# Edge records per chunk, one-compare selectors, and graph attention over pairs of row tiles

## The chip, the cores and the metric

One core of a Trainium2 chip. The time is device microseconds of one execution of the whole program. TensorE is called PE, VectorE DVE, ScalarE ACT, GpSimd POOL, SyncE SP, as in the profile.

## The reference

x is 4096 x 128. adj is 4096 x 4096, fp32, non-negative, sparse: row i has few entries outside the diagonal, and early rows have more of them than late ones.

```python
def conv(x, a, W, b):                        # three layers
    ax = a @ x
    h = ax + (1 + eps) * ax
    for i in range(3): h = relu(h @ W[i].T + b[i])
    return h
x = layernorm(x + concat(conv(x, adj, W1, b1), conv(x2, adj, W2, b2)) @ Wm.T + bm)

def gat_head(h, adj, W, a):                  # adj without its diagonal
    hW = h @ W
    hp, hm = (adj > 0) @ hW, (adj < 0) @ hW
    e = leaky_relu(concat(hp, hm) @ a)       # one score per node
    att = softmax(where(adj > 0, e[None, :], -9e15), axis=1)
    return att * adj @ hW
support = mean of three heads
out = de * gru(adj @ h, h, edge weights) + dn * gru(support, h, node weights)
x = layernorm(x + out)                       # de, dn: diagonal of adj
```

## The kernel before

The rows of adj form 32 tiles of 128 rows. The program runs in stages.

- **Adjacency product** (L980 to L982): adj times x and x2, on PE, with ACT and DVE splitting the operands. On the way PE, DVE and ACT keep marks of the non-zero entries.
- **Tables** (POOL, L652 to L676): constants, among them the index ramps `iota_e` and `pos_of`. POOL raises `tables_ok` at their end, and PE starts packing the marks after it.
- **Lists** (DVE L1418 to L1557): the columns are handled in eight chunks `c` of four row tiles (chunk 0: tiles 1 to 3). DVE finds up to K places of non-zeros per row (`scan`, `decode`, `sort`; K is 32 in chunk 0, otherwise 16). `place(c)` gives each row its interval of edge positions within the tile. A tile's edges fill GROUPS[t] groups of 128 edges: 11, 9, 7, 7, 6, 6, four of 5, ten of 4, eleven of 3; 139 in all. `selector(c, t)` writes R, rows x edges, that is 1 where an edge belongs to a row: `inside = iota_e < end` (L1509), then `(iota_e >= start) * inside` (L1513), into one of two buffers `r_buf[t % 2]`. SP stores it to `r_dram` (L477 to L479), and PE multiplies it with the row's record (L1034), which brings each edge its row, its slot and its neighbour. `edges(c, t)` (L1516 to L1539) reads that from PSUM in ten small operations: `row_of`, `slot_of`, `source` (the neighbour's index) and `adj_at` (the address of its adj entry). Then POOL gathers the adj entries (L677 to L680), a group per DMA. The order on DVE is selector(t), edges(t-1). A selector waits for the store of the tile before last's buffer, in the form `r_out >= 16 * (t - 1)`.
- **MLP, merge, layernorm, near scores, attention of tile 0**.
- **Gathered attention** of tiles 1 to 31 (POOL L707 to L713, ACT L907 to L927, PE L1294 to L1320, DVE L1672 to L1749). Per tile t: POOL gathers the neighbours' rows `h` (128 values and three scores) into `he_all`, a group per indirect DMA (L712); `one_hots` (L1676) writes, per group, which row each edge belongs to; `scores_in_slots` (L1686, L1689) spreads the scores over the slots; PE sums them per row (L1315, "slots"); `row_values` (L1692 to L1714) takes maximum, exponent (ACT L919) and reciprocal of the sum and splits these six values into three bf16 parts; PE spreads them back to edges (L1304, "ref"); `edge_weights` (L1716 to L1737) makes the softmax weight of each edge (exponent on ACT, L912) and the column for adj @ h; ACT multiplies the one-hots by the weights (L904); PE adds up the products (L1135) in `bank[4 + t % 2]`, ACT copies them out (L927) and SP stores them. 
- **GRU cells, last layernorm.**

The order of a step s of the attention is written out on each engine:

```python
# DVE:  one_hots(s + 1); edge_weights(s - 1); scores_in_slots(s + 1); row_values(s)
# PE:   ref(s - 1); slots(s); products(s - 2)
# ACT:  exp, first half of rows (s - 1); exp below (s); second half (s - 1); copy out (s - 2)
```

POOL gathers seven tiles ahead: tile t waits until the products of tile t - 7 are done (`rw_used >= FIRST[t - AHEAD + 1]`, L709). `rw` has 16 buffers for weighted rows, `rt` 32 for one-hots.

Of the kernel before, what the change touches and what calls it, by code (L numbers as in the profile page):

```python
# [13 lines left out]
U32 = mybir.dt.uint32  # L14
ALU = mybir.AluOpType
# [3 lines left out]
P = 128  # L19
N = 4096  # L20
# [29 lines left out]
AHEAD = 7  # L50


def he_places():

    at, places = 0, []
    for t in range(T):
        if at + GROUPS[t] > HE_SLOTS:
            at = 0
        places.append(at)
        at += GROUPS[t]  # L60
    for t in range(T):
        for u in range(max(0, t - AHEAD + 1), t):
            a, b = (set(range(places[x], places[x] + GROUPS[x])) for x in (t, u))
            assert not a & b, (t, u)
    return places
# [3 lines left out]
PIECES = [(t, g, min(g + n, GROUPS[t])) for t in range(1, T) for n in [(14, 7)[CHUNK_K[t // 4] == 32]] for g in range(0, GROUPS[t], n)]  # L69
# [12 lines left out]
def build(nc, a_tiles, adj_flat, xx, x_nat, diag, eps, w_t, w_b, wm_t, bm, gat_w, gat_wt, gat_a,  # L82
# [9 lines left out]
    with ctx:  # L92
# [102 lines left out]
        take = pieces_of(ring, 0, 4096 - NGR)  # L195
        ltri = take(P // 2, BF16)
        iota_e, pos_of, cap_of = take(MOST * P), take(MOST), take(T)
# [6 lines left out]
        ends = take(4)  # L204
        cnt_bf = take(2, BF16)
        is_slot, both = take(224), take(238)
        key_of, address = take(14), take(14)
        take = pieces_of(low, 0, 4096)
        r_buf = [take(MOST * P // 2, BF16) for _ in range(2)]
        inside = take(MOST * P // 2, BF16)  # L210
# [51 lines left out]
        masked_e = [pen[:, :, :].rearrange("p t n -> p (t n)").bitcast(F32)[:, a:b] for a, b in ((1056, 1920), (0, 1056))]  # L262
# [4 lines left out]
        in_slots, below = take(96).rearrange("p (h k) -> p h k", h=HEADS), take(96).rearrange("p (h k) -> p h k", h=HEADS)  # L267
        row6 = take(6)
        row6_rest = take(6)
        row6_parts = [take(9, BF16).rearrange("p (a c) -> p a c", a=3) for _ in range(2)]  # L270
        den3, no_slot = take(3), take(32)
        hit_sb = acc[:, :, :].rearrange("p h n -> p (h n)")
        ref6 = take(6 * MOST).rearrange("p (g c) -> p g c", c=6)
        edge_w = take(3 * MOST).rearrange("p (g h) -> p g h", h=HEADS)
        edge_wa = [take(3 * MOST).rearrange("p (g h) -> p g h", h=HEADS) for _ in range(2)]
# [40 lines left out]
        r_out = sem("r_out")  # L316
        rec_mm = sem("rec_mm")
# [141 lines left out]
        def _(sp):  # L459
# [17 lines left out]
            for t in range(1, T):  # L477
                sp.wait_ge(r_ok, t)
                sp.dma_start(r_dram[:, FIRST[t] * P:FIRST[t + 1] * P], r_buf[t % 2][:, 0:GROUPS[t] * P]).then_inc(r_out, 16)  # L479
            sp.wait_ge(lists_ok, 1)  # L480
            sp.wait_ge(r_out, 16 * (T - 1))
# [135 lines left out]
        def _(pool):  # L617
# [47 lines left out]
            nc.gpsimd.iota(pos_of, pattern=[[P, MOST]], base=0, channel_multiplier=1, allow_small_or_imprecise_dtypes=True)  # L665
# [11 lines left out]
            for t in range(1, T):  # L677
                pool.wait_ge(idx_ok, t)
                for q in range(FIRST[t], FIRST[t + 1]):
                    pool.indirect_dma_start(edge_a[:, q:q + 1], None, adj_flat, bass.IndirectOffsetOnAxis(ap=adj_at[:, q:q + 1], axis=0)).then_inc(ea_in, 16)  # L680
# [20 lines left out]
            with pool.Else():  # L701
# [5 lines left out]
                for t in range(1, T):  # L707
                    if t > AHEAD:
                        pool.wait_ge(rw_used, FIRST[t - AHEAD + 1])  # L709
                    for g in range(GROUPS[t]):  # L710
                        q = FIRST[t] + g
                        pool.indirect_dma_start(he_all[:, HE_AT[t] + g, :], None, h_dram[0:T].rearrange("t p c -> (t p) c"),  # L712
                                                bass.IndirectOffsetOnAxis(ap=source[:, q:q + 1], axis=0)).then_inc(he_in[t % 8], 16)  # L713
# [4 lines left out]
        def _(act):  # L718
# [36 lines left out]
            for c in range(NCH):  # L755
# [118 lines left out]
            def gathered_attention():  # L874
# [21 lines left out]
                def heads_rows(t, first, end):  # L896
                    for g in range(first, end):
                        q = FIRST[t] + g
# [4 lines left out]
                        for h in range(HEADS):  # L903
                            ins = nc.scalar.activation(rw[q % RW_SLOTS][:, h, :], rt[q % RT_SLOTS], ACT.Copy, scale=edge_wa[t % 2][:, g, h:h + 1])  # L904
                        ins.then_inc(rw_heads, 1)

                for s in range(1, T + 2):  # L907
                    if 1 <= s - 1 < T:
                        t = s - 1
                        half = GROUPS[t] // 2  # L910
                        act.wait_ge(arg_ok, t)
                        nc.scalar.activation(edge_w[:, 0:GROUPS[t], :], edge_w[:, 0:GROUPS[t], :], ACT.Exp).then_inc(exp_ok, 1)  # L912
                        act.wait_ge(wa_ok, t)
                        act.wait_ge(rt_ok, FIRST[t + 1])
                        heads_rows(t, 0, half)
                    if s < T:
                        K = CHUNK_K[s // 4]
                        act.wait_ge(below_ok, s)
                        nc.scalar.activation(below[:, :, 0:K], below[:, :, 0:K], ACT.Exp).then_inc(belowexp_ok, 1)  # L919
                    if 1 <= s - 1 < T:  # L920
                        heads_rows(t, half, GROUPS[t])
                    if 1 <= s - 2 < T:
                        t = s - 2
                        if t >= 2:
                            act.wait_ge(tile_stored[t % 2], 16 * (t // 2))
                        act.wait_ge(rw_used, FIRST[t + 1])
                        nc.scalar.activation(agg_out_sb[t % 2].rearrange("p h n -> p (h n)"), bank[4 + t % 2][:, :], ACT.Copy).then_inc(tile_out, 1)  # L927
# [32 lines left out]
        def _(pe):  # L960
# [61 lines left out]
            def records(c):  # L1022

                K = CHUNK_K[c]
                W = 2 * K + 3
                pe.wait_ge(rec_ok, c + 1)
                for n, (t, first, end) in enumerate(PIECES):
                    if t in chunk_tiles(c):
                        pe.wait_ge(r_ok, t)
                        if n >= 2:  # L1030
                            pe.wait_ge(rec_read, n - 1)
                        for g in range(first, end):
                            o = (g - first) * W
                            mm = nc.tensor.matmul(bank[5 + n % 2][:, o:o + W], r_buf[t % 2][:, g * P:(g + 1) * P], rec(c)[:, t - chunk_tiles(c)[0], :],  # L1034
                                                  start=(g == first), stop=True, skip_group_check=True)
                        mm.then_inc(rec_mm, 1)
# [90 lines left out]
            def products(t):  # L1127
# [3 lines left out]
                for g in range(GROUPS[t]):  # L1131
# [3 lines left out]
                    nc.tensor.matmul(bank[4 + t % 2][:, :], he_all[:, HE_AT[t] + g, 0:P], rw[q % RW_SLOTS].rearrange("p h n -> p (h n)"),  # L1135
# [140 lines left out]
            def gathered_attention():  # L1276
# [17 lines left out]
                for s in range(1, T + 2):  # L1294
                    if 1 <= s - 1 < T:
                        t = s - 1
                        if t > 2:
                            pe.wait_ge(ref_read, t - 2)
# [790 lines left out]
```

## Time and profile before

| | us |
|---|---|
| three runs | 1294.5, 1300.72, 1304.18 (median 1300.72) |
| the profiled execution | 1297.66 |
| its span | 1295.7 |

| engine | busy us | share | instructions |
|---|---|---|---|
| PE | 886.2 | 68% | 3847 |
| DVE | 901.5 | 70% | 3187 |
| ACT | 620.9 | 48% | 1321 |
| POOL | 317.8 | 25% | 386 |

| stage | from to, us |
|---|---|
| adjacency product | 0 to 372 |
| tables and lists | 372 to 680 |
| MLP to attention of tile 0 | 678 to 897 |
| gathered attention, tiles 1 to 31 | 897 to 1146 |
| GRU, layernorm | 1146 to 1296 |

An engine counts as busy while it executes; waits, branches and the issue of DMAs do not count. The granted TensorE clock is given as a share of full speed; its mean was 0.818. The two levels are 1.2 and 2.4 GHz.

### The profile page before, as it was taken

To read this page: it belongs to the slowest core of one execution; us is meant where nothing else is said; L and a number is where in the kernel's file an instruction comes from. 1 tells how busy PE (TensorE), PEld (TensorE's weight loads), DVE (VectorE), ACT (ScalarE), POOL (GpSimd) and SP (SyncE) were. 2 spreads that over 40 slices of the span, in tenths; PEclk is the share of its full clock that TensorE was granted. 3 is DMA by queue.
4 is the path that set the end of the run, shared out by engine and by line. 5 is a ranking of instruction groups with operands and counts; after the bars stand their busy time and mean duration, and the time that the engine had idled before them with its cause. 6 is when DMAs were issued, how large, how long until landed. Compare 5 with 4: busy or idle time off the path is not lost.

```text
span 1295.7 us, 16460 instructions
## 1 busy us (share of the span) xinstructions
PE 886.2 (68%) x3847; PEld 561.5 (43%) x3847; DVE 901.5 (70%) x3187; ACT 620.9 (48%) x1321; POOL 317.8 (25%) x386
## 2 busy tenths in 40 slices
PE   8999999999952121122219985097798786669884
PEld 6877777787740010000004673044444343324331
DVE  5776776776759887888870331867778777727878
ACT  7888888889850000000006310184677665533331
POOL 2000000000030465544351000977154534100000
PEclk9999999999985555555559977598699888879997
DMA  7777777777720000000002093434033322252542
GB/s 230 236 231 221 239 231 220 238 232 225 233 80 1 28 25 20 13 17 12 13 20 67 20 160 45 146 74 91 13 72 70 70 68 62 52 179 95 181 160 68
DMA packets 102805, 144.33 MB, mean 111 GB/s; under 512 B 17488, under 2 KB 75360, under 8 KB 102608
## 3 DMA queue, kind: packets, MB, share of 16 engines
q1 hardware_dynamic: 93424, 133.38, 34.4%
q0 software_dynamic: 9312, 10.21, 4.4%
q8 instruction: 22, 0.36, 0.1%
q14 instruction: 47, 0.39, 0.1%
HBM read 122.64 MB, written 20.91 MB: 111 GB/s over the span
## 4 chain that ended last, share of the span: by engine, by line
PE 41%; DVE 38%; DMA 8%; issue 6%; ACT 4%; SPq 1%; POOL 1%; DVEq 0%; ACTq 0%; POOLq 0%
PE bank L980 8%; PE bank L982 7%; PE bank L981 7%; DMA codes<-rden_dram 3%; PE bank L1054 3%; DVE low L1429 3%; DMA ring<-a_tiles 2%; DVE high L1737 2%; DVE low L1426 2%; PE bank L1135 2%; PE bank L1125 2%; DVE low L1513 2%; DVE weights L1642 2%; PE bank L1288 2%; DVE ring L1676 2%
## 5 line engine op out<-in xcount | busy, mean ns | idle before, releaser
L980 PE MATMUL bank<-a_parts,x_parts 128*128 128x512 f32 x512 | 203.9, 398 | 5.4 <-DVE a_parts L1400 5.0
L981 PE MATMUL bank<-a_parts,x_parts 128*128 128x512 f32 x512 | 200.3, 391 | 0.0
L982 PE MATMUL bank<-a_parts,x_parts 128*128 128x512 f32 x512 | 200.3, 391 | 0.0
L712 POOL DMA_INDIRECT codes<-h_dram,e_sc x139 | 162.8, 1171 | 145.2 <-PE bank L1135 98.5
L1400 DVE TENSOR_TENSOR a_parts<-ring,a_parts 128x512 fp32r<-128x512 f32 x256 | 165.5, 688 | 39.2 <-ACT a_parts L733 36.0
L680 POOL DMA_INDIRECT e_sc<-adj_flat,ring x139 | 135.2, 973 | 165.9 <-DVEq L1539 123.2
L733 ACT ACTIVATE a_parts<-ring 128x512 fp32r<-128x512 f32 x256 | 147.3, 623 | 36.1 <-DMA ring<-a_tiles 31.4
L1135 PE MATMUL bank<-high,codes 128*128 128x512 f32 x278 | 146.9, 680 | 0.3 <-ACT high L904 0.3
L904 ACT ACTIVATE high<-ring,v 128x128 f32<-128x128 f32 x417 | 128.0, 387 | 14.3 <-DVE v L1733 13.4
L735 ACT ACTIVATE codes<-ring 128x1024 f32 (+1 forms) x128 | 133.5, 1043 | 0.0
L761 ACT ACTIVATE ring<-bank 128x512 bf16<-128x512 f32 x32 | 19.0, 597 | 228.6 <-PE bank L999 228.6
L980 PEld LDWEIGHTS bank<-a_parts,x_parts 128*128 128x128 f32 x512 | 96.6, 189 | 36.8 <-DVE a_parts L1400 16.3
L982 PEld LDWEIGHTS bank<-a_parts,x_parts 128*128 128x128 f32 x512 | 96.5, 189 | 20.7
L981 PEld LDWEIGHTS bank<-a_parts,x_parts 128*128 128x128 f32 x512 | 96.7, 189 | 18.9
L1034 PE MATMUL bank<-ring,low 128*128 128x35 bf16 (+1 forms) x139 | 10.5, 206 | 121.1 <-DVE low L1513 71.5
L652 POOL MEMSET v<- 128x1024 bf16 x1 | 1.0, 951 | 362.8 <-PE bank L982 362.8
L1135 PEld LDWEIGHTS bank<-high,codes 128*128 128x128 f32 x278 | 57.9, 219 | 65.3 <-issue 54.4
L1396 DVE TENSOR_TENSOR x_parts<-low,x_parts 128x256 fp32r<-128x256 f32 x128 | 54.1, 423 | 44.1 <-ACT x_parts L729 43.2
L767 ACT ACTIVATE high<-bank,wb_sb 128x512 f32<-128x512 f32 x48 | 33.0, 687 | 83.2 <-PE bank L1054 83.2
L1405 DVE TENSOR_TENSOR low<-low,codes 128x512 int32<-128x512 int32 x64 | 44.3, 693 | 24.7 <-ACT codes L735 24.7
L1034 PEld LDWEIGHTS bank<-ring,low 128*128 128x128 bf16 x139 | 7.0, 112 | 125.6 <-DVE low L1513 72.3
L1020 PE MATMUL bank<-ring 128*128 128x4 bf16 (+1 forms) x8 | 1.5, 187 | 85.3 <-DVE ring L1485 85.3
(229 smaller groups left out, 1528.9 us busy)
## 6 DMA issues: line engine op xcount, KB each, us to landing
ring<-a_tiles SPq DMA_DIRECT2D x128, 512.0 KB, 4.3
low<-xx SPq DMA_DIRECT2D x128, 128.0 KB, 3.4
agg_dram<-codes SPq DMA_DIRECT2D x32, 256.0 KB, 2.4
codes<-agg_dram SPq DMA_DIRECT2D x8, 768.0 KB, 7.0
codes<-rden_dram SPq DMA_DIRECT2D x8, 768.0 KB, 8.7
codes<-r_dram SPq DMA_DIRECT2D x1, 4448.0 KB, 20.5
h_dram<-low SPq DMA_DIRECT2D x14, 256.0 KB, 7.9
e_sc<-adj_flat,ring POOLq DMA_INDIRECT x139, 2.4
```

The costliest lines, as they stand in the source:

```text
L680: pool.indirect_dma_start(edge_a[:, q:q + 1], None, adj_flat, bass.IndirectOffsetOnAxis(ap=adj_at[:, q:q + 1], axis=0)).then_inc(ea_in, 16)
L712: pool.indirect_dma_start(he_all[:, HE_AT[t] + g, :], None, h_dram[0:T].rearrange("t p c -> (t p) c"), bass.IndirectOffsetOnAxis(ap=source ...
L733: nc.scalar.activation(a_parts[(2 * k + u) % 4][:, 0, :], a_slot[k % 4][:, u * CH:(u + 1) * CH], ACT.Copy).then_inc(a_high, 1)
L735: nc.scalar.activation(signs[:, bass.ds(n + k, 1), :].rearrange("p r n -> p (r n)"), a_slot[k % 4], ACT.Sign).then_inc(a_signed, 1)
L904: ins = nc.scalar.activation(rw[q % RW_SLOTS][:, h, :], rt[q % RT_SLOTS], ACT.Copy, scale=edge_wa[t % 2][:, g, h:h + 1])
L980: nc.tensor.matmul(o, x_low_part, a_high_part, start=False, stop=True, skip_group_check=True)
L981: nc.tensor.matmul(o, x_high_part, a_low_part, start=False, stop=True, skip_group_check=True)
L982: mm = nc.tensor.matmul(o, x_high_part, a_high_part, start=False, stop=True, skip_group_check=True)
L1135: nc.tensor.matmul(bank[4 + t % 2][:, :], he_all[:, HE_AT[t] + g, 0:P], rw[q % RW_SLOTS].rearrange("p h n -> p (h n)"), start=(g == 0), st ...
L1396: nc.vector.tensor_tensor(x_parts[:, k % 2, 1, :], x_slot[k % 2], x_parts[:, k % 2, 0, :], ALU.subtract).then_inc(x_parted, 1)
L1400: nc.vector.tensor_tensor(a[:, 1, :], a_slot[k % 4][:, u * CH:(u + 1) * CH], a[:, 0, :], ALU.subtract).then_inc(a_parted, 1)
L1405: nc.vector.tensor_tensor(code_bits.rearrange("p (t n) -> p t n", t=2), code_bits.rearrange("p (t n) -> p t n", t=2), codes[:, bass.ds(C * ...
```

## The change

Four things change.

- **Batches.** The attention runs over 17 batches: tiles 1, 2, 3 alone, then pairs (4, 5) to (30, 31), of 11, 9, 7, 13, 11, 10, 9, 8, 8, 8, 8, 7, 6, 6, 6, 6, 6 groups. Each operation that ran per tile runs per batch, twice as wide, except that the subtraction of the maximum and the masking of empty slots run per tile. `AHEAD` is 4 batches. On DVE `edge_weights(s - 1)` comes ahead of `one_hots(s + 1)`.
- **Selectors.** A row's interval is the set of positions e with (e - middle)^2 below a bound. ACT computes the square (two buffers of 6 groups), DVE compares it in one operation. `place` has three small operations more, for the middle and the bound.
- **Records.** `selectors(c)` writes the four selectors of a chunk one after the other, then `edges(c)` reads all four tiles' records in one pass of nine operations (in chunk 0 a pass per tile). PE adds the two parts of a record in PSUM with two matmuls in place of one matmul and a DVE addition. The store semaphore is split by buffer. The gathers of adj entries start per chunk.
- **Tables.** POOL writes `pos_of` and a new `tile_base` for all 139 groups, a ramp and a fill per tile.

The core of the diff:

```diff
-AHEAD = 7
+AHEAD = 4
+SUB = 6
+BATCHES = [[1], [2], [3]] + [[t, t + 1] for t in range(4, T, 2)]
...
-            nc.gpsimd.iota(pos_of, pattern=[[P, MOST]], base=0, channel_multiplier=1, allow_small_or_imprecise_dtypes=True)
+            for t in range(1, T):
+                nc.gpsimd.iota(pos_of[:, FIRST[t]:FIRST[t + 1]], pattern=[[P, GROUPS[t]]], base=0, channel_multiplier=1, allow_small_or_imprecise_dtypes=True)
+                nc.gpsimd.memset(tile_base[:, FIRST[t]:FIRST[t + 1]], float(t * P * N - 1))
...
-                for t in range(1, T):
-                    if t > AHEAD:
-                        pool.wait_ge(rw_used, FIRST[t - AHEAD + 1])
+                for b in range(NBATCH):
+                    if b >= AHEAD:
+                        pool.wait_ge(rw_used, START[b - AHEAD + 1])
...
+            pack_out(0)
+            for c in range(NCH):
+                if c + 1 < NCH:
+                    pack_out(c + 1)
+                act.wait_ge(mid_ok, c + 1)
+                for n, (t, first, end) in enumerate(SUBS):
+                    if t in chunk_tiles(c):
+                        if n >= 2:
+                            act.wait_ge(r_ok, n - 1)
+                        i = t - chunk_tiles(c)[0]
+                        nc.scalar.activation(square[n % 2][:, 0:(end - first) * P], iota_e[:, first * P:end * P], ACT.Square,
+                                             bias=minus_mid[:, i:i + 1]).then_inc(square_ok, 1)
...
+                            for g in range(GROUPS[t]):
+                                o = (FIRST[t] + g - FIRST[tiles[0]]) * (K + 2)
+                                r = r_buf[t % 2][:, g * P:(g + 1) * P]
+                                nc.tensor.matmul(bank[5 + n % 2][:, o:o + K + 2], r, whole, start=(o == 0), stop=True, skip_group_check=True)
+                                mm = nc.tensor.matmul(bank[5 + n % 2][:, o:o + K + 1], r, rest, start=False, stop=True, skip_group_check=True)
...
+            def selectors(c):
+
+                for n, (t, first, end) in enumerate(SUBS):
+                    if t in chunk_tiles(c):
+                        i = t - chunk_tiles(c)[0]
+                        if first == 0 and t > 2:
+                            dve.wait_ge(rows_mm, t - 2)
+                            dve.wait_ge(r_out[t % 2], 16 * ((t - 1) // 2))
+                        dve.wait_ge(square_ok, n + 1)
+                        nc.vector.tensor_scalar(r_buf[t % 2][:, first * P:end * P], square[n % 2][:, 0:(end - first) * P], half_sq[:, i:i + 1], None,
+                                                ALU.is_lt).then_inc(r_ok, 1)
...
-                tiles = list(chunk_tiles(c))
-                for i, t in enumerate(tiles):
-                    selector(c, t)
-                    if i:
-                        edges(c, t - 1)
-                edges(c, tiles[-1])
+                selectors(c)
+                edges(c)
...
-                for s in range(1, T + 1):
-                    if s + 1 < T:
+                for s in range(NBATCH + 1):
+                    if 0 <= s - 1 < NBATCH:
+                        edge_weights(s - 1)
+                    if s + 1 < NBATCH:
                         one_hots(s + 1)
-                    if 1 <= s - 1 < T:
-                        edge_weights(s - 1)
-                    if s + 1 < T:
                         scores_in_slots(s + 1)
-                    if s < T:
+                    if s < NBATCH:
                         row_values(s)
```

## Rows read from the trace of the kernel before

**Rows 1.** Page, part 2: busy tenths in 40 slices of the span (32.4 us each)

```profile
DVE  5776776776759887888870331867778777727878
...
PEclk9999999999985555555559977598699888879997
```

**Rows 2.** Timeline, chunk 0 of the lists: start us, us, engine, line, operation

```profile
421.77 0.16 DVE L1494 COPY ring<-bank 128x3 f32<-128x3 f32 x1
...
443.84 0.34 DVE L1443 CAST low<-low 128x192 int32<-128x192 f32 x1
```

**Rows 3.** Timeline, chunk 6 of the lists; in brackets idle time before and its releaser

```profile
639.91 0.17 DVE L1494 COPY ring<-bank 128x4 f32<-128x4 f32 x1
...
642.24 9.13 SPq L479 DMA_DIRECT2D r_dram<-low  x4
...
644.01 0.62 DVE L1513 SCALAR_TENSOR_TENSOR low<-ring,low 128x384 bf16<-128x384 f32 x1 [1.34 <-DMA r_dram<-low]
...
647.73 0.15 DVE L1528 TENSOR_SCALAR e_nat<-bank 128x3 f32<-128x3 f32 x1
...
649.59 0.17 DVE L1538 TENSOR_SCALAR ring<-ring 128x3 int32<-128x3 f32 x1
...
655.42 0.23 DVE L1443 CAST low<-low 128x128 int32<-128x128 f32 x1
```

**Rows 4.** Timeline, chunk 2 of the lists

```profile
507.21 0.88 DVE L1513 SCALAR_TENSOR_TENSOR low<-ring,low 128x640 bf16<-128x640 f32 x1 [3.72 <-DMA r_dram<-low]
```

**Rows 5.** Window, late attention: length; PE, PEld, DVE, ACT, POOL busy (instructions); clock; DMA

```profile
1055.00:1142.00 87.00, 61.27 (x201) 29.30 (x199) 66.12 (x355) 49.54 (x163) 22.66 (x24) 0.86 0.25 59
```

**Rows 6.** Timeline, attention over two tiles of three groups

```profile
1113.43 0.17 DVE L1713 CAST v<-v 128x6 bf16<-128x6 f32 x1
...
1114.61 2.81 PE L1135 MATMUL bank<-high,codes 128*128 128x512 f32 x6
...
1120.45 0.22 PE L1304 MATMUL bank<-v,codes 128*128 128x18 bf16 x3 [3.03 <-DVEq L1714]
...
1120.57 0.84 PE L1315 MATMUL bank<-codes,ring 128*128 128x48 f32 x6
...
1121.25 4.50 PE L1135 MATMUL bank<-high,codes 128*128 128x512 f32 x6
...
1122.68 0.85 DVE L1737 TENSOR_SCALAR high<-weights,e_nat,e_sc 128x128 f32<-128x128 f32 x3
...
1126.70 0.17 DVE L1713 CAST v<-v 128x6 bf16<-128x6 f32 x1
1127.04 0.68 DVE L1676 TENSOR_SCALAR ring<-weights,e_nat 128x128 f32<-128x128 f32 x3 [0.16 <-DVE v L1713]
```

**Rows 7.** Waits of POOL, and line L712, in the attention

```profile
POOL codes L712 <- PE bank L1135: 98.5, 24, 30.5
...
L712 POOL DMA_INDIRECT codes<-h_dram,e_sc x88: 938/944/1143, 935.2 to 1106.9; - x88
...
DMA to landing us min/median/max: 2.5/2.9/4.0
```

**Rows 8.** Timeline, POOL between the adjacency product and the lists

```profile
374.92 0.66 POOL L662 MEMSET ring<- 128x1 f32 x18
...
376.89 0.16 POOL L665 IOTA ring<- 128x11 f32 x1
```

**Rows 9.** Groups by form, DVE, lists: busy us, mean ns, idle before

```profile
L1513 DVE SCALAR_TENSOR_TENSOR low<-ring,low 128x384 bf16<-128x384 f32 x11 | 6.8, 619 | 4.4 <-DMA r_dram<-low 4.1
...
L1509 DVE TENSOR_SCALAR low<-ring 128x384 bf16<-128x384 f32 x11 | 4.6, 419 | 1.0 <-DVE ring L1538 0.9
```

**Rows 10.** Groups by form, ACT, whole span

```profile
L761 ACT ACTIVATE ring<-bank 128x512 bf16<-128x512 f32 x32 | 19.0, 597 | 228.6 <-PE bank L999 228.6
```

**Rows 11.** Timeline, gathers of POOL before and in the attention

```profile
811.62 23.81 POOL L712 DMA_INDIRECT codes<-h_dram,e_sc  x1 [0.30 <-issue]
...
935.20 0.94 POOL L712 DMA_INDIRECT codes<-h_dram,e_sc  x1 [30.49 <-PE bank L1135]
```

More of the change, by code:

```diff
@@ L14 @@
 U32 = mybir.dt.uint32
+U16 = mybir.dt.uint16
 ALU = mybir.AluOpType
@@ L49, with subs_upto @@
 RT_SLOTS = 32
[L50 removed]
+AHEAD = 4
+SUB = 6
+BATCHES = [[1], [2], [3]] + [[t, t + 1] for t in range(4, T, 2)]
+NBATCH = len(BATCHES)
+SIZE = [sum(GROUPS[t] for t in b) for b in BATCHES]
+START = [FIRST[b[0]] for b in BATCHES] + [NGR]
 def he_places():
     at, places = 0, []
[L56 to L57 removed]
+    for n in SIZE:
+        if at + n > HE_SLOTS:
             at = 0
         places.append(at)
[L60 to L64, printed above, removed]
+        at += n
+    for b in range(NBATCH):
+        for u in range(max(0, b - AHEAD + 1), b):
+            x, y = (set(range(places[k], places[k] + SIZE[k])) for k in (b, u))
+            assert not x & y, (b, u)
     return places
 HE_AT = he_places()
[L69 removed]
+PIECES = [(0, [1]), (0, [2]), (0, [3])] + [(c, list(range(4 * c, 4 * c + 4))) for c in range(1, NCH)]
+SUBS = [(t, g, min(g + SUB, GROUPS[t])) for t in range(1, T) for g in range(0, GROUPS[t], SUB)]
+def subs_upto(t):
+    return len([x for x in SUBS if x[0] <= t])
 def chunk_tiles(c):
@@ L315, in build @@
         r_ok = sem("r_ok")
-        r_out = sem("r_out")
-        rec_mm = sem("rec_mm")
+        mid_ok = sem("mid_ok")
+        square_ok = sem("square_ok")
+        rows_mm = sem("rows_mm")
+        r_out = [sem(f"r_out{i}") for i in range(2)]
         rec_read = sem("rec_read")
@@ L753, in _, with pack_out @@
             sums_out(NBLK - 1)
-            for c in range(NCH):
+            def pack_out(c):
                 if c:
@@ L903, in heads_rows @@
                         for h in range(HEADS):
-                            ins = nc.scalar.activation(rw[q % RW_SLOTS][:, h, :], rt[q % RT_SLOTS], ACT.Copy, scale=edge_wa[t % 2][:, g, h:h + 1])
+                            ins = nc.scalar.activation(rw[q % RW_SLOTS][:, h, :], rt[q % RT_SLOTS], ACT.Copy, scale=edge_wa[b % 2][:, g, h:h + 1])
                         ins.then_inc(rw_heads, 1)
-                for s in range(1, T + 2):
-                    if 1 <= s - 1 < T:
[L909 to L915, printed above, removed]
-                    if s < T:
[L917 to L927, printed above, removed]
@@ L1024, in records @@
                 K = CHUNK_K[c]
-                W = 2 * K + 3
                 pe.wait_ge(rec_ok, c + 1)
-                for n, (t, first, end) in enumerate(PIECES):
-                    if t in chunk_tiles(c):
-                        pe.wait_ge(r_ok, t)
+                for n, (of, tiles) in enumerate(PIECES):
+                    if of == c:
                         if n >= 2:
                             pe.wait_ge(rec_read, n - 1)
[L1032 to L1036, printed above, removed]
+                        for t in tiles:
+                            whole, rest = rec(c)[:, t - chunk_tiles(c)[0], 0:K + 2], rec(c)[:, t - chunk_tiles(c)[0], K + 2:2 * K + 3]
+                            pe.wait_ge(r_ok, subs_upto(t))
+                            for g in range(GROUPS[t]):
[3 more added lines that the diff above has]
+                                mm = nc.tensor.matmul(bank[5 + n % 2][:, o:o + K + 1], r, rest, start=False, stop=True, skip_group_check=True)
+                            mm.then_inc(rows_mm, 1)
             pack(0)
@@ L1527, in edges @@
+            def edges(c):
+                K = CHUNK_K[c]
+                for n, (of, tiles) in enumerate(PIECES):
+                    if of == c:
+                        q = slice(FIRST[tiles[0]], FIRST[tiles[-1] + 1])
+                        m = q.stop - q.start
+                        dve.wait_ge(rows_mm, tiles[-1])
+                        src = bank[5 + n % 2][:, 0:m * (K + 2)].rearrange("p (g w) -> p g w", w=K + 2)
                         hit = is_slot[:, 0:m * K].rearrange("p (g k) -> p g k", g=m)
-                        nc.vector.tensor_scalar(row_of[:, q], src[:, :, 2 * K + 2], -1.0, None, ALU.add)
```

286 lines of the change are left out of this document (154 added, 132 removed).

## Prediction

> **What bounds the kernel now.** I read the slices of the span first. Three parts show: up to about 370 us the adjacency product; from 388 to 680 us, where PEclk stands at 5 tenths and DVE is the busiest engine, the lists of edges; and the attention, 897 to 1146 us [rows 1]. The change touches the second and the third, and a short table-building piece between the first two. Then I read each part in the timeline, since the shares over the whole span mix them.
>
> In the lists, DVE runs one instruction stream: per row tile two wide operations write a selector, then ten small ones read the records that PE made with it. Everything else (PE, ACT, POOL's gathers) follows DVE. The part that the change rewrites runs from a chunk's first `place` operation to the next chunk's decoding: 22.07 us for chunk 0 (three tiles, 421.77 to 443.84) [rows 2], and 15.51 us for chunk 6 (639.91 to 655.42), of which 1.34 us are a wait of the second selector for the first tile's store [rows 3]. A store lands 1.77 us after its issue there (642.24 to 644.01). In chunk 2 the same wait was 3.72 us [rows 4].
>
> In the attention DVE, ACT and PE hand each other work through one tile and none is full: between 1055 and 1142 us DVE is busy 66.12 of 87 us, PE 61.27, ACT 49.54 [rows 5]. Two row tiles of three groups take 13.27 us (1113.43 to 1126.70, the last operation of the row values) [rows 6]. POOL's gathers of neighbour rows stand idle until products free their slots, 98.5 us in 24 times, and nobody is seen waiting for them: seven tiles of lead hide them [rows 7].
>
> **The change, part by part.**
>
> *Tables.* 31 index ramps and 31 fills replace one ramp, on POOL, before the semaphore that lets PE start packing. A ramp took 0.16 us and a fill 0.037 us (18 in 0.66) [rows 8]: 31 x 0.197 - 0.16 = 5.9 us at most; ramps that overlap would give about 4.8. PE and DVE have nothing else to do there. I take **+5.5**.
>
> *Selectors.* The compare that remains is of the form of L1509: 0.419 us for three groups. The other, L1513 at 0.619 us, goes, for all 31 tiles [rows 9]. What ACT gets in exchange, a square over the same width, is bounded by zero (hidden) and by an activation of 512 columns, 0.597 us [rows 10]. It is hidden: ACT waits otherwise in this part, and the squares start after the first third of `place`, whose three new small operations (0.16 us each) add 0.5 us per chunk.
>
> *Records read once per chunk.* Today four tiles take four passes of ten operations; one pass took 647.73 to 649.59, 1.9 us, plus about 0.3 of start [rows 3]. Three passes go, and one longer pass of nine operations remains, about 2.3 us at 12 groups. PE gets two short matmuls per group in place of one, some 0.6 us for the last tile, which now nobody covers.
>
> *The store wait.* With selectors back to back, the third needs the first tile's store landed and the fourth the second's. That wait is paid in every chunk. For chunk 6: place 1.2 + 0.5, two selectors until 2.6, store of the first lands at 2.15 + 1.8 = 3.95, third selector until 4.4, fourth until 4.9 (its store was issued behind the first on SP), PE 0.6, edges 2.3: about 7.8 against 15.51, saved **7.7** [rows 3, 9]. By the same sum the other chunks of three and four groups save 8 to 8.6 each, chunks 1 and 2 (four to seven groups, the 3.72 us wait) 9.4 and 11.4, and chunk 0, with K = 32, goes from 22.07 to about 13.8, saving 8.3. Together **-70**. The lower end is a store that takes 4.3 us, as in [rows 4], in all chunks: 2.5 us more in eight chunks, -50.
>
> *Address gathers.* They now start per chunk, so the last burst starts when the lists end: 13 x 1.25 us, some 16 us behind, where it is 6 us now. Their first reader is the attention at 897 us, 217 us later. Costs nothing; the cover is the MLP and normalisation stage.
>
> *Attention in pairs.* A tile's 6.63 us holds 0.85 + 0.68 us of DVE work by group, L1737 and L1676 [rows 6]; the other 5.1 us is a fixed sequence of small, dependent operations. Pairs pay it once per two tiles. Two split operations, wider rows, and PE's reference matmul, which the one-hot operations covered and now don't (0.4 us), give back about 1.3. So a pair of 3-group tiles could run in 13.27 - 5.1 + 1.3 = 9.5 us if nothing else held it. Something does, in my reading: **the gathers.** The lead falls from seven tiles to four batches, and batch b may only be gathered once all products of batch b-4 are done. PE issues those products behind the reference matmuls of batch b-3 and the slot matmuls of batch b-2, so they come late, and the scores of batch b stand one batch ahead of their row values. The loop from the row values of b-3 to those of b-1, two periods, is, for n groups:
>
> - reference matmuls 0.35, slot matmuls 0.28n (0.84 for three groups), products 0.94n (2.81 for three groups at full clock) [rows 6];
> - semaphore to POOL 0.25, then n-1 gathers of 0.94 us plus 0.30 of issue, 1.25 us apart, and 2.9 us until the last has landed [rows 7, 11];
> - scores and row values of a batch: 3.3 us for one tile today (from the end of L1737 at 1123.53 to 1126.87) [rows 6], about 4.1 with twice the columns.
>
> For n = 6: 0.35 + 1.7 + 5.6 + 0.25 + 6.25 + 2.9 + 4.1 = 21.2 us, period 10.6 against 13.27. For n = 8: 26.5, period 13.3 against about 14.6 (one more group adds 0.7 us to a tile). There are five batches of six, one of seven, four of eight: 5 x 2.7 + 2 + 4 x 1.3 = -21 us; the larger ones (9 to 13 groups) also fill the 16 buffers for weighted rows, and I give them nothing. Against that stands the start: today POOL's 52nd gather begins at 935.20, released by the first products [rows 11], and batch 4 (11 groups) would start there too and land at 935.2 + 10 x 1.25 + 2.9 = 950.6, while its scores could start at about 944: +7.
>
> Products are not always fast: the six matmuls that took 2.81 us at 1114.61 took 4.50 at 1121.25, after PE had been idle 3.03 us, not 1.30 [rows 6]. The new loop leaves PE idle about 3 us per batch, the longer of these two. If every other batch pays the difference (3.4 us for six groups), a period grows by 0.85 us and the -21 becomes about -12. With the start that is between -14 and -5. I take **-9**.
>
> **Sum**, against the profiled execution of 1297.66 us (3 us under the median of the three runs): 5.5 - 70 - 9 = -73.5, **1224 us**.
>
> **The rivals.**
>
> *A: the gathers are hidden after all.* POOL never showed as a releaser of DVE [rows 7], which speaks for it; the shorter lead against it. Then the sequence of DVE and ACT sets the period, 9.5 us for six groups and some 11.4 for eight: 5 x 3.8 + 5 x 3.2 = -35 in place of -9, **1198 us**.
>
> *B: the stores are slow.* -50 in place of -70: **1244 us**. For it: one of seven such waits was 3.72 us [rows 4], and stores now come closer together. Against it: the others were like the 1.34 us of [rows 3].
>
> *C: the tensor clock stays at its 1.2 GHz level in the attention.* There the granted clock is 0.86 now [rows 5]. Slots and products double: the loop becomes 28.9 us for six groups (14.4 each) and 36.7 for eight (18.4 each), so the pairs lose 5 x 1.2 + 4 x 3.8, with the larger batches about 4 x 5 more: +41, **1274 us**. For it: the slow products after a 3.03 us pause [rows 6]; against it: the batches are longer too. The Trainium skill's "TensorE: Matmul & The Clock Gate", section on HAM oscillation, describes this case: a kernel whose matmul bursts are separated by waits for transfers starts each burst at the low clock. The pair in rows 6 agrees in direction.
>
> *D, the other side: slower gathers.* Outside the loop one gather lasted 23.81 us (at 811.62) [rows 11]. Gathers of the last 13 batches are 99, and half of them lie on the loop. To turn -73.5 into +13 they must cost (73.5 + 13) / 50 = 1.7 us more each, 3 us in place of 1.25. That gives **1311 us** and decides from there on. Against it: 88 gathers in the attention have a median of 944 ns and a maximum of 1143 [rows 7]. The Trainium skill's "GPSIMD Engine Reference", Specifications, speaks for it: GpSimd shares its SBUF interfaces with VectorE and contends with DVE operations that have two SBUF inputs, and more of DVE's operations are of that kind when a batch is wider. The 1143 ns shows little of it.
>
> *E: no list gain.* If ACT's squares, not DVE, set the lists (a table load and slow squares, say 2 us per tile), 31 x 1.5 = 46 of the 70 us go: 1270. Against it: 0.597 us [rows 10] is shorter than the time a tile has.
>
> **How the numbers follow.** My forecast 0.58 (its own range 1208 to 1238); A 0.13; B 0.13; C 0.09; D 0.03; E 0.04. From 1198 to 1250 holds the forecast, A's upper half and B: 0.8. A measurement of this kernel tells about 1% (13 us) from no change. All cases but D lie more than 1% under 1300, so faster 0.95, same 0.03, slower 0.02.
>
> **What would show each step.** The lists end near 616 us, not 680; per chunk, third selectors wait for a store about 1.3 us, and no L1513-like operation is left. PE's first packing starts about 5 us later. In the attention, DVE's first score operation of a batch waits for a gather (about 1 us per six-group batch and some 7 us at batch 4), and a pair of three-group tiles takes 10.5 to 11.5 us; if it takes 9.5 with no such wait, A holds, and if over 13 at half clock, C. The forecast would be wrong above all if the batches are bound by something the one-tile loop never showed, such as the 16 weighted-row buffers, or if squares arrive late at the selectors.

## The result and the profile after

The changed kernel takes 1250.71 us (median of four runs, 1246.38 to 1253.29), the kernel before 1298.07 beside it: ratio 0.963, 95% interval 0.958 to 0.968. The forecast was 1224 us with a range of 1198 to 1250, so the median lies 0.7 us beyond its upper end, less than the four runs differ; of the 73.5 us that it counted on, 47 came. The profiled execution took 1251.18 us, its span 1249.5, and that is 46.2 us less than the span of before. By stage, each boundary read from the timeline:

| stage | before | after | difference | forecast |
|---|---|---|---|---|
| start to the first `place` of the lists | 421.8 | 427.6 | +5.8 | +5.5 |
| from there to the end of the lists | 258.6 | 197.2 | -61.4 | -70 |
| MLP to attention of tile 0 | 216.6 | 222.1 | +5.5 | 0 |
| gathered attention | 249.15 | 256.7 | +7.5 | -9 |
| rest | 149.5 | 146.0 | -3.6 | 0 |

So the whole gain lies in the lists, and the attention, which was to gain, lost. That the total still came close to the range is owed to the lists alone: the attention moved the other way than forecast. In part 2 of the page of after, the slices are now 31.2 us each; compare [rows 1]:

```profile
DVE  5676776776775888787602517567555565617878
...
PEclk9999999999996555555599875795867888879997
```

DVE, at 7 and 8 tenths in the attention of before, stands at 5 and 6 there after the first of its slices: DVE has less to do and waits more. The waits of the attention, 847 to 1104 us (engine, tile, line, releaser: us in total, times, longest):

```profile
POOL codes L730 <- PE bank L1169: 113.5, 12, 45.9
ACT v L951 <- DVE v L1747: 98.7, 16, 16.1
...
DVE weights L1722 <- DMA codes<-h_dram,e_sc: 27.8, 7, 7.7
...
DVE v L1776 <- ACT v L944: 20.6, 17, 3.0
DVE high L1783 <- PE bank L1169: 17.5, 21, 2.1
DVE v L1769 <- PE bank L1339: 13.4, 17, 2.0
```

L1722 opens the scores of a batch; before, the scores never waited for a gather. L1776 is the step behind ACT's exponent of the edge weights, L1783 writes node columns into the 16 buffers, L1769 reads the reference matmul. The granted clock over this stage fell from 0.86 to 0.79:

```profile
847.00:1104.00 257.00, 198.57 (x695) 112.90 (x695) 146.10 (x682) 146.03 (x482) 93.84 (x99) 0.79 0.26 58
```

DVE's busy time went from 190.8 to 146.1 us, which is what pairs were to save. It bought nothing. One turn of the loop through the gathers, late in the stage, in the timeline of after:

```profile
1046.42 0.17 DVE L1759 CAST v<-v 128x12 bf16<-128x12 f32 x1
...
1046.80 0.31 PE L1339 MATMUL bank<-v,codes 128*128 128x18 bf16 x6 [5.73 <-DVEq L1760]
...
1046.96 2.77 PE L1351 MATMUL bank<-codes,ring 128*128 128x48 f32 x12
...
1049.54 8.86 PE L1169 MATMUL bank<-high,codes 128*128 128x512 f32 x14
...
1058.67 0.94 POOL L730 DMA_INDIRECT codes<-h_dram,e_sc  x1 [10.15 <-PE bank L1169]
...
1068.18 0.26 DVE L1722 TENSOR_TENSOR weights<-e_sc,e_nat 128x96 f32<-128x96 f32 x1 [4.78 <-DMA codes<-h_dram,e_sc]
...
1072.03 0.17 DVE L1759 CAST v<-v 128x12 bf16<-128x12 f32 x1
```

It is the forecast's loop, step for step: end of row values, reference and slot matmuls, products, first gather when the last product is done, scores 9.5 us later, next row values. Two periods took 25.6 us. The forecast had 21.2 for six groups, and 22.1 with the seven-group products of this turn.

### The profile page after: what moved, and what is told of

The parts are those of the page before. It is cut to its first block, busy times and chain, and to the rows that moved or that the text cites. A ratio compares the mean times of both kernels' runs of the same rounds, so it can differ in the third digit from the quotient of the medians.

```text
span 1249.5 us, 16075 instructions
## 1 busy us (share of the span) xinstructions
PE 900.7 (72%) x3986; PEld 580.7 (46%) x3986; DVE 795.5 (64%) x2664; ACT 635.5 (51%) x1328; POOL 317.0 (25%) x447
## 4 chain that ended last, share of the span: by engine, by line
PE 47%; DVE 26%; DMA 12%; issue 5%; ACT 5%; POOL 4%; SPq 1%; DVEq 0%; ACTq 0%; POOLq 0%
PE bank L1169 7%; PE bank L1012 7%; PE bank L1014 6%; PE bank L1013 6%; DMA ring<-a_tiles 4%; PE bank L1088 4%; DVE low L1466 3%; POOL codes L730 3%; PE bank L1351 2%; DVE low L1463 2%; PE bank L1159 2%; DMA codes<-rden_dram 2%; DVE weights L1678 2%; PE bank L1322 2%; DMA r_dram<-low 2%
## 5 line engine op out<-in xcount | busy, mean ns | idle before, releaser
L936 ACT ACTIVATE high<-ring,v 128x128 f32<-128x128 f32 x417 | 125.1, 386 | 8.0 <-DVE v L1779 8.0
L1169 PEld LDWEIGHTS bank<-high,codes 128*128 128x128 f32 x278 | 60.4, 224 | 78.6 <-issue 62.7
L792 ACT ACTIVATE ring<-ring 128x384 f32<-128x384 uint16 (+4 forms) x17 | 11.5, 675 | 101.5 <-DVEq L1539 99.6
L1068 PE MATMUL bank<-ring,low 128*128 128x18 bf16 (+1 forms) x139 | 11.7, 182 | 71.1 <-DVE low L1556 67.9
L747 ACT ACTIVATE x_parts<-low 128x256 fp32r<-128x256 f32 x128 | 52.4, 410 | 16.5 <-PE bank L1014 12.0
L1351 PE MATMUL bank<-codes,ring 128*128 128x48 f32 (+1 forms) x278 | 52.1, 364 | 6.8 <-DVE codes L1725 6.8
```

What stands on the lines that cost most here:

```text
L1169: nc.tensor.matmul(bank[4 + t % 2][:, :], he_all[:, HE_AT[b] + q - START[b], 0:P], rw[q % RW_SLOTS].rearrange("p h n -> p (h n)"), start=( ...
L1351: mm = nc.tensor.matmul(bank[s % 2][:, i * w:(i + 1) * w], rt[q % RT_SLOTS], masked_e[s % 2][:, o:o + w], start=(o == 0), stop=True, skip_ ...
```

## The experiments

All are edits of the changed kernel, and ratios are against the kernel before on the same chip. "Attention" is the time from the first one-hot to the last copy-out in the profile.

**1. Single tiles, old order.** The lists of the change with the attention of before.

```diff
-BATCHES = [[1], [2], [3]] + [[t, t + 1] for t in range(4, T, 2)]
+BATCHES = [[t] for t in range(1, T)]
-AHEAD = 4
+AHEAD = 7
...
+                    if s + 1 < NBATCH:
+                        one_hots(s + 1)
                     if 0 <= s - 1 < NBATCH:
                         edge_weights(s - 1)
                     if s + 1 < NBATCH:
-                        one_hots(s + 1)
                         scores_in_slots(s + 1)
```

> The lists of the changed kernel with the attention over single tiles, seven tiles of gather lead and the one-hots ahead of the edge weights, as before. The changed kernel's attention takes 256.7 us, that of before 249.1. Theory (the pairs lost time, the lists gained it): the attention is back at about 249 us, the whole about 7 to 8 us under the changed kernel, some 1243 us. Rival (the pairs are neutral or gain, and the 7 us are a lower clock of TensorE that comes with the earlier start): the attention stays near 256 us, the whole at 1250 or above.

Measured: 1235.44 us, ratio 0.955 (0.953 to 0.957), attention 246.7 us. The lists alone are worth more than the whole change; the pairs as built took 10 us of it back. That is the theory, with the attention 2 us below the expected 249.

**2. Single tiles, new order.** As 1, without the last part of the edit.

> As the run beside it, single tiles and seven tiles of lead, but with the edge weights ahead of the one-hots, as the changed kernel has them. Theory: DVE waits for PE's reference matmul once per tile, 0.46 us where nothing covers it, 31 times: 10 to 14 us longer than the run with the old order. Rival: DVE waits later for ACT and PE in any case, so the order costs nothing, within 3 us.

Measured: 1246.67 us, 0.962 (0.960 to 0.965), attention 257.2 us, 10.5 us longer than in 1. The waits, first of 1, then of 2:

```profile
ACT v L951 <- DVE v L1747: 46.8, 31, 16.2
...
DVE v L1769 <- PE bank L1339: 2.8, 5, 0.9
```

```profile
ACT v L951 <- DVE v L1747: 70.6, 31, 16.2
...
DVE v L1769 <- PE bank L1339: 16.3, 31, 0.9
```

DVE's wait for the reference matmul grew by 13.5 us, as expected. But ACT's wait for the row values (L951) grew by 23.8: the one-hots, moved behind the edge weights, now lie between the moment at which ACT gets weights and the moment at which it may go on to the next exponent, with half of the weighted rows queued behind that. The order is shown to cost 10.5 us; that it costs them by this path is read from the waits and the order of the code, and ACT's order alone was not changed.

**3. A longer lead.** Each gather waits only for the products that last read its own buffer, and stays at most seven batches ahead (`he_free` works out the count).

```diff
...
-                    if b >= AHEAD:
-                        pool.wait_ge(rw_used, START[b - AHEAD + 1])
                     for g in range(SIZE[b]):
                         q = START[b] + g
+                        free = he_free(b, g)
+                        if free:
+                            pool.wait_ge(rw_used, free)
```

> The changed kernel, but each gather waits only for the products that last used its own buffer of the 62 (at most seven batches ahead), in place of all products of the batch four back. Theory (the short lead of the gathers is what the pairs lost): the 27.8 us in which the scores wait for gathers go, TensorE's pauses shorten with them, attention 257 to about 225 us, total about 1218. Rival (16 buffers for weighted rows, ScalarE's order and the clock bind the wide batches): the waits move to those, attention above 250 us, total 1243 or more.

Measured: 1212.09 us, 0.936 (0.934 to 0.938), attention 226.4 us, as the theory had it, and no wait of the scores for gathers is left. A batch of six groups takes 9.18 us (two row values in a row):

```profile
1026.79 0.17 DVE L1767 CAST v<-v 128x12 bf16<-128x12 f32 x1
...
1035.97 0.17 DVE L1767 CAST v<-v 128x12 bf16<-128x12 f32 x1
```

That is close to the 9.5 us that rival A gave to the sequence of DVE and ACT. What binds now, in the waits:

```profile
ACT v L959 <- DVE v L1755: 70.0, 16, 16.1
...
DVE v L1784 <- ACT v L952: 21.4, 17, 3.2
...
DVE high L1791 <- PE bank L1177: 17.1, 21, 1.4
DVE v L1777 <- PE bank L1347: 11.5, 17, 2.1
```

L959, L1784, L1791 and L1777 are L951, L1776, L1783 and L1769 of the changed kernel, eight lines on.

**4. One constant.** `AHEAD = 6` in place of 4; the 62 buffers hold any six batches in a row.

```diff
-AHEAD = 4
+AHEAD = 6
```

> The changed kernel with AHEAD = 6 in place of 4, one constant; the 62 buffers hold any six batches in a row. Theory (the lead of the gathers): two more batches in the loop turn 2 periods into 4, so the gathers are hidden for all sizes, as in the run with a wait per buffer: attention 226 to 229 us, total about 1212. Rival (that run gained by gathers released one by one, in step with the products, not by the lead): attention stays above 240 us, total 1230 or more.

Measured: 1210.91 us, 0.935 (0.933 to 0.937), attention 223.0 us. It is the lead and not the finer release: 34 us of the attention hang on one constant.

**5. Lead and old order.** Experiment 3, with the one-hots first again wherever three batches in a row fit the 32 one-hot buffers. (With 13 + 11 + 10 groups they do not, and the old order would wait for itself. That is one step of the eighteen, not three as the expected texts of this run and the next say.)

```diff
+                    early = sum(SIZE[max(s - 1, 0):s + 2]) <= RT_SLOTS
+                    if s + 1 < NBATCH and early:
+                        one_hots(s + 1)
                     if 0 <= s - 1 < NBATCH:
                         edge_weights(s - 1)
                     if s + 1 < NBATCH:
-                        one_hots(s + 1)
+                        if not early:
+                            one_hots(s + 1)
                         scores_in_slots(s + 1)
```

> The run with a wait per gather buffer, with the one-hots ahead of the edge weights again wherever three batches in a row fit the 32 one-hot buffers (all but three steps). Theory: PE's reference matmul is covered again, DVE's wait for it falls from 11.5 us to about 3, attention 226.4 to about 219 us, total about 1205. Rival (ScalarE's exponent, for which DVE waits 21.4 us, comes no earlier, so the wait only moves there): attention within 2 us.

Measured: 1191.5 us, 0.919 (0.915 to 0.922), attention 202.0 us; the expectation of 219 was short by 17. Of the waits, beside those of 3:

```profile
ACT v L959 <- DVE v L1755: 41.2, 16, 16.2
...
DVE high L1791 <- PE bank L1177: 10.2, 16, 1.4
...
DVE v L1784 <- ACT v L952: 9.1, 17, 1.8
...
DVE v L1777 <- PE bank L1347: 3.0, 3, 1.9
```

DVE's wait for the reference matmul shrank by the 8.5 us that were forecast for the run. The rest is ACT: it waits 28.8 us less for the row values, so DVE waits 12.3 us less for its exponent and 6.9 us less for free buffers.

**6. Short lead and old order.**

> The changed kernel with its lead of four batches, and the one-hots ahead of the edge weights again in all but three steps. With a long lead this order was worth 24 us (226.4 to 202.0). Theory (with the short lead the loop through the gathers is the bound, and the one-hots do not lie on it): most of the 24 us is not to be had, attention 244 to 252 us in place of 256.7, the scores wait 40 us or more for gathers in place of 27.8. Rival (the two costs add up, each on its own path): attention 232 us, the waits for gathers unchanged.

The edit is that of 5, on the changed kernel itself. Measured: 1250.5 us, 0.962 (0.959 to 0.965), attention 253.4 us, a little over the 244 to 252 expected, and:

```profile
DVE weights L1722 <- DMA codes<-h_dram,e_sc: 41.5, 9, 11.8
```

What DVE and ACT save turns into waiting for gathers, 27.8 to 41.5 us. The four runs make a square: attention 256.7 as built, 253.4 with the old order, 226.4 with the lead, 202.0 with both. The loop through the gathers binds the changed kernel, and it hides most of what the order costs.

**7. Smaller batches at the start.** Tiles 1 to 7 alone, pairs from 8 on, on experiment 3 and on experiment 5.

```diff
-BATCHES = [[1], [2], [3]] + [[t, t + 1] for t in range(4, T, 2)]
+BATCHES = [[t] for t in range(1, 8)] + [[t, t + 1] for t in range(8, T, 2)]
```

> The run with a wait per gather buffer (attention 226.4 us, total 1212), with tiles 1 to 7 alone and pairs from 8 on: batches of at most 10 groups after tile 2. Theory (the 16 buffers for weighted rows bind the wide batches): the 17.1 us in which the node columns wait for products fall below 10, and batches 8 to 11 run in less than the 38 us they took; two more batches cost about 5 us each: attention 222 to 227 us. Rival (the waits are only moved from elsewhere, wide batches are not worse): attention 232 us or more.

> A wait per gather buffer, the one-hots first where they fit, and tiles 1 to 7 alone: the three separate gains together (attention 202.0 us with the first two). Theory (the 16 buffers for weighted rows bind batches of 11 and 13 groups): the node columns' wait of 10.2 us falls below 4 and the attention gains 3 to 7 us as it did without the order (226.4 to 219.9): 195 to 199 us, total about 1186. Rival (with the order restored the wide batches no longer lose): two more batches cost their fixed part, attention 202 to 208 us.

Measured: on 3, attention 219.9 us (226.4 without), total 1208.66, 0.934 (0.932 to 0.937); on 5, attention 201.9 (202.0 without), total 1195.58, 0.921 (0.918 to 0.925). The wait for the 16 buffers shrinks in both, 17.1 to 5.6 us and 10.2 to 3.4 us. With the new order that is worth 6.5 us, with the old one nothing, where 3 to 7 us were expected: the cost of two more batches may eat it, which no run shows.

**8. The stores of the selectors.** First, the gathers of adj entries held back until all lists are done.

```diff
+            pool.wait_ge(idx_ok, len(PIECES))
             for n, (c, tiles) in enumerate(PIECES):
-                pool.wait_ge(idx_ok, n + 1)
```

> The changed kernel, with the gathers of the adjacency entries started only when all lists are done. Theory (gathers in flight make the stores of the selectors land late): the 19.3 us in which selectors wait for stores fall to about 11 (1.35 us in each of eight chunks), and the eight stretches from 81.5 to about 73 us. Rival (the second store of a chunk, issued 0.35 us behind the first, delays it): the waits stay at 17 to 21 us. In both the total may grow, since 139 gathers of 1.25 us then end at about 800 us and the neighbour rows come after them.

Then the changed kernel with only the even tiles' selectors stored during the lists.

```diff
-                sp.dma_start(r_dram[:, FIRST[t] * P:FIRST[t + 1] * P], r_buf[t % 2][:, 0:GROUPS[t] * P]).then_inc(r_out[t % 2], 16)
+                if t % 2 == 0:
+                    sp.dma_start(r_dram[:, FIRST[t] * P:FIRST[t + 1] * P], r_buf[t % 2][:, 0:GROUPS[t] * P]).then_inc(r_out[t % 2], 16)
...
-                            dve.wait_ge(r_out[t % 2], 16 * ((t - 1) // 2))
+                            if t % 2 == 0:
+                                dve.wait_ge(r_out[0], 16 * ((t - 1) // 2))
```

> The changed kernel with the selectors of odd tiles not stored during the lists; what is loaded later for them is other data, written in 16 stores after the lists, so the attention of these tiles computes on other values. Only the lists are to be compared. Theory (two stores issued 0.35 us apart delay each other): the third selector of a chunk waits about 1.35 us, as before, the fourth not at all, the waits fall from 15 to 19 us to about 10, the stretches from 77 to 81.5 to about 73 us. Rival (the landing varies with other traffic, the gathers of the chunk before): the waits stay at 13 to 18 us.

Measured: waits for stores 14.7 us in all with late gathers, 13.9 us with half of the stores (19.3 in the changed kernel, 15.4 to 18.9 in the other runs with its lists); the eight stretches sum to 75.9 and 77.2 us against 81.5. The 14.7 us lie between the 11 of the theory and the 17 to 21 of its rival. The totals, 1245.86 us (0.962, 0.959 to 0.965) and one run of 1239.44, say little: the first has its gathers of neighbour rows later, the second computes on other data. The waits of the third selector in chunks 5 and 6, with half of the stores, and then in chunks 4 to 6 with late gathers, in chunk 6 with the fourth selector's too:

```profile
568.56 0.42 DVE L1560 TENSOR_SCALAR low<-ring 128x384 bf16<-128x384 f32 x1 [2.51 <-DMA r_dram<-low]
...
595.09 0.42 DVE L1560 TENSOR_SCALAR low<-ring 128x384 bf16<-128x384 f32 x1 [2.87 <-DMA r_dram<-low]
```

```profile
542.39 0.49 DVE L1556 TENSOR_SCALAR low<-ring 128x512 bf16<-128x512 f32 x1 [1.32 <-DMA r_dram<-low]
...
567.90 0.42 DVE L1556 TENSOR_SCALAR low<-ring 128x384 bf16<-128x384 f32 x1 [1.49 <-DMA r_dram<-low]
...
592.95 0.42 DVE L1556 TENSOR_SCALAR low<-ring 128x384 bf16<-128x384 f32 x1 [1.46 <-DMA r_dram<-low]
594.47 0.42 DVE L1556 TENSOR_SCALAR low<-low,ring 128x384 bf16<-128x384 f32 x1 [1.09 <-DMA r_dram<-low]
```

Two theories fall short. In chunks 3 to 6 a store without a second one behind it still lands late, so it is not the second store; the waits that went with half of the stores are mainly those for odd tiles (3.4 us in chunks 0 and 1, 1.1 in chunk 7), which this edit leaves out. With the gathers held back, the waits of chunks 4, 5 and 7 fall from 2.27, 2.74 and 2.51 us to 1.32, 1.49 and 1.38, near the 1.34 of [rows 3], and that of chunk 6 from 3.27 to 2.55; but chunk 3 waits 3.67 us with late gathers too, against 3.68. The DMA view shows what else ran. Chunk 3 of the changed kernel (518.5 to 523.5 us; queue: transfers, MB, share; then the stores: count, KB each, us to landing), chunk 4 (546.5 to 550), and chunk 5 with late gathers (565 to 568.2):

```profile
q8 instruction: 1, 0.02, 2.0%
...
r_dram<-low SPq DMA_DIRECT2D x2, 128.0 KB, 4.0
```

```profile
r_dram<-low SPq DMA_DIRECT2D x2, 128.0 KB, 2.7
```

```profile
r_dram<-low SPq DMA_DIRECT2D x1, 128.0 KB, 1.7
r_dram<-low SPq DMA_DIRECT2D x1, 96.0 KB, 1.7
```

So a store lands in 1.7 us by itself, and in 2.6 to 3.0 in chunks 4 and 5 when the last gather was issued less than 0.9 us before it (in chunk 7, with gathers as close, the first store landed in 1.6 us and the second late). Every store of the lists that took longer, 3.0 to 4.3 us, had a load of instructions (16 KB on q8) beside it; so had the 3.72 us wait of [rows 4]. Chunk 3 itself makes the comparison: in nine of the eleven runs with these lists a load came beside its stores, and it waited 3.0 to 3.9 us; in experiment 1 and in the second run of experiment 7 none came, and it waited 1.5 and 1.4. A load beside a store is not enough, though: after a store at 550.33 us in the changed kernel one started 1.3 us behind the issue, and the store landed in 1.7. The gathers' part, 4.6 us of the waits, is shown by holding them back; that of the instruction loads is seen beside the stores and was not tried.

## Why the prediction was off

*Tables.* Forecast +5.5. The ramps and fills took 380.43 to 384.51, 4.1 us:

```profile
380.43 0.18 POOL L682 IOTA ring<- 128x11 f32 x1
...
384.40 0.11 POOL L683 MEMSET ring<- 128x3 f32 x1
...
384.73 3.86 POOL L687 TENSOR_SCALAR_AFFINE_SELECT ring<-ring 128x16 bf16<-128x16 bf16 x16
```

From POOL's first fill behind the adjacency product to the end of the tables it was 12.33 us before, and 14.0 to 14.1 us in every run with the change: the term is +1.7. Of the +5.8 in the table, 3.5 are the adjacency product, which is not changed but ended at 375.9 us here and at 372.4 before (370.7 to 374.7 in the other runs). That +5.5 and +5.8 agree is luck. Two things were mis-sized: the ramps and fills took 3.9 us more than the one ramp of before, not 5.5, and the 16 selects behind them took 3.86 us where they had taken 6.05, since the first of those had lasted until DVE's predicated copies ended (last section).

*Lists.* Forecast -70, measured -60.7 in the eight stretches (142.2 to 81.5 us), -65 in the run with the shortest ones at the normal order of gathers. The step that missed is the store wait: about 11 us of waits (1.35 in each of eight chunks) lay in the sum, 19.3 came, which is 8 of the 9 us. The chunk of [rows 3] in the timeline of after:

```profile
597.69 0.16 DVE L1531 COPY ring<-bank 128x4 f32<-128x4 f32 x1
...
600.04 4.82 SPq L494 DMA_DIRECT2D r_dram<-low  x4
...
603.61 0.42 DVE L1556 TENSOR_SCALAR low<-ring 128x384 bf16<-128x384 f32 x1 [3.27 <-DMA r_dram<-low]
...
607.05 0.23 DVE L1480 CAST low<-low 128x128 int32<-128x128 f32 x1 [0.15 <-DVE ring L1578]
```

9.36 us against a forecast 7.8, of 15.51 before; without the wait it would be 6.1. Place, selectors (0.42 us), squares hidden on ACT (0.6 us) and the single pass of `edges` (604.79 to 607.05, 2.3 us) were as worked out. The forecast moved the gathers to bursts and called that free, looking only at who reads them; who shares the way with them was not asked. Rival E (squares set the pace) fell: DVE waited 1.35 us in all for squares. Rival B held for part of its price.

*Attention.* Forecast -9, measured +7.5. The forecast's own rival A gives a first division: without the loop through the gathers the pairs were to take 35 us less than before, 214 us, and with the long lead of experiment 3 they took 226.4, 12 more; the loop was priced at 26 us and cost 30.3. These steps stand behind it.

- "Pairs pay it once per two tiles": right. With the lead and the order repaired, pairs take 202.0 us against 246.7 for single tiles, -44.7.
- "PE's reference matmul, which the one-hot operations covered and now don't (0.4 us)": the wait itself was sized well (0.55 us in the loop above, behind 1046.80), but the move of the one-hots costs more than that wait, 24.4 us with the long lead. It also puts their whole length (1.26 us for six groups) between ACT's first half of rows and its second. The forecast looked at what the moved operations had covered, and not at who waits for what now stands behind them.
- The gathers: the mechanism was right, and the size was short. From the long lead to the short one the attention loses 30.3 us (226.4 to 256.7). In the loop above, the slot matmuls took 2.77 us where 1.7 were forecast, and the products 8.86 us for seven groups, 6.6 at the full clock. With the gathers PE waits longer for the row values (47.7 us, 27.8 with the long lead), and the clock goes with it: 0.79 over the stage with the short lead, 0.85 with the long one, 0.89 with both repairs. Rival C thus held in part, as a consequence of the forecast's loop and not in its place. The Trainium skill's "TensorE: Matmul & The Clock Gate", section on HAM oscillation, says that matmul bursts separated by waits for transfers start at the low clock; these three figures agree with it in direction.
- The end of the stage, which the sum put at nothing: it costs 14.8 us behind the last row values, where it was 7.1, since a last batch is two tiles. That is the whole loss: counted from the start of the attention, the last row values come at 242 us in both kernels.

On the way there the changed kernel was 11.2 us behind the kernel before by the row values of tile 11 (the forecast had +7 for the start, and there the wait at batch 4 was 7.7 us, but "I give them nothing" for the batches of 9 to 13 groups was too little), 14 us behind by tile 15 and 12.2 by tile 19, where the eight-group batches were to gain 5 us; the later batches only made that up, and the five of six groups gained 8.4 us, not the 13.5 that stood there ahead of the allowance for slow products. (The forecast's terms for eight groups add up to 26.1 us and not 26.5, which changes its -9 by less than 1 us.)

Rival A's time (1198) was reached only with both repairs, which is not A's case. Rival D fell: the 99 gathers of the loop had a median of 945 ns and a maximum of 1053, so they were not slower than the 944 ns of [rows 7]. The contention of GpSimd with DVE that the Trainium skill's "GPSIMD Engine Reference" names under Specifications does not show in these times.

*MLP to tile 0.* Forecast 0, measured +5.5, and 2.0 to 6 us in the other runs with these lists. 2.7 us of it are 64 small matmuls that ran at a granted clock of 0.50 where it was 0.61 before (13.8 us, 11.1 before, the same in all these runs), 0.9 us the MLP's first matmuls, at 0.92 against 0.95. The rest is not explained, nor why the clock was lower, and nothing was tried for it.

*Rest.* Forecast 0, measured -3.6; the runs with these lists lie between 144.8 and 149.1 us there, at 149.5 before, with the code unchanged. This is not explained either.

## What to carry to other kernels

A lead counted in batches is not the lead counted in tiles: where work is batched, write down the loop from the release of a buffer to its next use, and count how many periods it spans; here one constant (4 to 6 batches) was worth 34 us. Where two blocks on an engine change places, ask of each other engine what it receives between them, and not only which wait the moved block had covered. When a change gains less than its parts promise, repair the parts one at a time and together, since the binding loop hides what the others cost: the old order was worth 3 us with the short lead and 24 with the long one.

## What was not expected of the hardware

The landing of a store of 96 to 128 KB took 1.7 us, 2.6 to 3.0 close behind a burst of indirect gathers on another queue, and over 4 with a load of instructions beside it. And a POOL operation stood still beside DVE: of the 16 selects of L669 in the kernel before, the first took 2.41 us and ended at 379.70, 0.05 us after the last of DVE's predicated copies; the other 15, and all 16 in the changed kernel, where the copies were over, took 0.20 to 0.21 us each. The fills and ramps ahead of it, which read no tile, ran beside the same copies at the same speed in both kernels.

```profile
373.09 6.55 DVE L1413 COPY_PREDICATED codes<-ident_u,zeros 128x128 uint8<-128x128 uint8 x32
...
377.29 2.41 POOL L669 TENSOR_SCALAR_AFFINE_SELECT ring<-ring 128x16 bf16<-128x16 bf16 x1
```
